# Scores put next to the outputs, and layer-norm rows spread by ScalarE, in a two-FFN attention block

### Which function is being tuned?

```python
x = x + 0.5 * ffn(layernorm(x), W_r, W_k, W_v, mu_r, mu_k)
x = x + attn(layernorm(x), Wq, Wk, Wv, Wg, Wo, gamma, beta)
x = x + 0.5 * ffn(layernorm(x), W_r, W_k, W_v, mu_r, mu_k)

def ffn(x, ...):            # x_prev: x one position earlier in time
    xr = mu_r * x + (1 - mu_r) * x_prev
    xk = mu_k * x + (1 - mu_k) * x_prev
    return sigmoid(xr @ W_r.T) * (square(relu(xk @ W_k.T)) @ W_v.T)

def attn(x, ...):           # per head, over time
    q, k, v, a = x @ Wq.T, x @ Wk.T, x @ Wv.T, sigmoid(x @ Wg.T)
    h = a_t[:, None] * h + k_t[:, None] * v_t[None, :]
    y_t = q_t @ h
    return layernorm(y, gamma, beta) @ Wo.T
```

### What was edited?

Three things are changed. In the attention units the scores of the unit before move from behind Q to behind K, next to the outputs, and on VectorE their mask moves behind `scale_k`. In the FFN steps from the third on (29 rows of layer norm) TensorE's four spreading matmuls are dropped: ScalarE copies each row from PL, or applies the exponential to it, in eight pieces of 32 partitions x 256 columns straight into `nm` and `rs`. The second step (i = 1) has a form of its own: the squares of the third x stand between its relus, and the statistics and the layer norm of that x lie in its R stage. Waits on the counters of ready rows change with this (`row_ops` gives the increments of a row).

```diff
+def row_ops(L):
+    return 8 if lx(2) <= L <= lx(A0) or L > lx(F2 + 1) else 1
...
 # TensorE
             def ffn(i):
                 nxt = i + 1 < NSTEP
                 for m in range(NJ):
                     ffn_k(i, m)
-                    if nxt and m == 0:
+                    if nxt and i != 1 and m == 0:
                         xstats(i + 1)
-                    elif nxt and m == 2:
-                        bcast_mean(lx(i + 1))
-                    elif nxt and m == 4:
-                        bcast_rstd(lx(i + 1))
                 for m in range(NJ):
                     ffn_r(i, m)
+                    if i == 1 and m == 0:
+                        xstats(i + 1)
...
                 proj("Q", N, "wq", t_q)
-                if N >= 1:
-                    scores(N - 1)
                 proj("K", N, "wk", t_kk)
                 if ln:
                     bcast_mean(L)
+                if N >= 1:
+                    scores(N - 1)
                 if N >= 2:
                     outputs(N - 2)
...
 # ScalarE
+            def quad(buf, q, h):
+                return buf[32 * q:32 * q + 32, HW * h:HW * h + HW]
+
+            def ln_square(L):
+                e.wait_ge(t_stat, L + 1)
+                e.activation(msq[:, :], PL[0:64, 0:HW], AF.Square).then_inc(a_sq, 1)
+
+            def ln_spread_mean(h):
+                for q in range(4):
+                    e.copy(quad(nm, q, h), PL[32 * h:32 * h + 32, 0:HW]).then_inc(a_nm, 1)
+
+            def ln_log(L):
+                e.wait_ge(v_var, L + 1)
+                e.activation(msq[:, :], msq[:, :], AF.Ln, bias=epsb[:]).then_inc(a_ln, 1)
+                e.wait_ge(a_ln, L + 1)
+
+            def ln_spread_rstd(h):
+                for q in range(4):
+                    e.activation(quad(rs, q, h), msq[32 * h:32 * h + 32, :], AF.Exp, scale=-0.5).then_inc(a_rs, 1)
...
+            def ffn_second():
+                i, L = 1, lx(2)
+                for m in range(4):
+                    relu(i, m)
+                for m in range(4, NJ):
+                    squares(2, 2 * m - 8)
+                    squares(2, 2 * m - 7)
+                    relu(i, m)
+                e.wait_ge(v_app, 4 * (i + 1))
+                ln_square(L)
+                ln_spread_mean(0)
+                sigmoid(i, 0)
+                ln_spread_mean(1)
+                sigmoid(i, 1)
+                ln_log(L)
+                ln_spread_rstd(0)
+                ln_spread_rstd(1)
+                for m in range(2, NJ):
+                    sigmoid(i, m)
                 for j in range(NJ):
-                    squares(2, j)
+                    squares(3, j)
 
             def ffn(i):
...
                 relu(i, 0)
                 if nxt:
-                    ln_mean(L)
+                    e.wait_ge(v_app, 4 * (i + 1))
+                    ln_square(L)
+                    ln_spread_mean(0)
                 relu(i, 1)
                 if nxt:
-                    ln_rstd(L)
+                    ln_spread_mean(1)
                 relu(i, 2)
                 if nxt:
-                    ln_nm(L, v_app, 4 * (i + 1))
+                    ln_log(L)
+                    ln_spread_rstd(0)
                 relu(i, 3)
-                relu(i, 4)
                 if nxt:
-                    ln_rs(L)
-                for m in range(5, NJ):
+                    ln_spread_rstd(1)
+                for m in range(4, NJ):
                     relu(i, m)
...
 # VectorE
+            def ffn_second():
+                i = 1
+                for j in range(3):
+                    mix_r(i, j)
+                square_k(i, 0)
+                mix_r(i, 3)
+                mix_r(i, 4)
+                square_k(i, 1)
+                mix_r(i, 5)
+                square_k(i, 2)
+                mix_r(i, 6)
+                mix_r(i, 7)
+                u_carry(i + 1)
+                for m in range(3, NJ):
+                    square_k(i, m)
+                var(lx(i + 1))
+                for p in range(4):
+                    x_centre(i + 1, p)
+                ffn_tail(i)
...
-                if N >= 1:
-                    mask_s(N - 1)
                 if j == 2 and a >= 1:
                     var(ly(a - 1))
...
                 scale_k(N)
+                if N >= 1:
+                    mask_s(N - 1)
```

More of the change, by code:

```diff
@@ L81, with rows_done, by_matmul @@
 AU_LAST = [max(n for n in AU.values() if n % 3 == b) // 3 + 1 for b in range(3)]
+def row_ops(L):
+    return 8 if lx(2) <= L <= lx(A0) or L > lx(F2 + 1) else 1
+def rows_done(L):
+    return sum(row_ops(n) for n in range(L + 1))
+def by_matmul(L):
+    return sum(row_ops(n) == 1 for n in range(L + 1))
 def tile(j):
@@ L401, in stats @@
                 if L > 0:
-                    e.wait_ge(a_rs, L)
+                    e.wait_ge(a_rs, rows_done(L - 1))
                 for j in range(NJ):
@@ L426, in bcast_mean @@
             def bcast_mean(L):
-                e.wait_ge(a_ems, L + 1)
+                e.wait_ge(a_ems, by_matmul(L))
                 e.wait_ge(v_var, L + 1)
@@ L431, in bcast_rstd @@
             def bcast_rstd(L):
-                e.wait_ge(a_ep_row, L + 1)
-                e.wait_ge(a_nm, L + 1)
+                e.wait_ge(a_ep_row, by_matmul(L))
+                e.wait_ge(a_nm, rows_done(L))
                 spread(eps_).then_inc(t_fb2, 1)
@@ L522, in ffn @@
                     e.wait_ge(s_betab, 1)
-                    e.wait_ge(a_rs, lx(i + 1) + 1)
+                    e.wait_ge(a_nm, rows_done(lx(i + 1)))
                     for m in range(NJ):
@@ L716, in ln_nm @@
                     e.wait_ge(s_before, before)
-                e.wait_ge(t_fb1, L + 1)
+                e.wait_ge(t_fb1, by_matmul(L))
                 e.copy(nm[:], PL[:, :]).then_inc(a_nm, 1)
             def ln_rs(L):
-                e.wait_ge(t_fb2, L + 1)
+                e.wait_ge(t_fb2, by_matmul(L))
                 e.copy(rs[:], PL[:, :]).then_inc(a_rs, 1)
+            def quad(buf, q, h):
[13 more added lines that the diff above has]
+                    e.activation(quad(rs, q, h), msq[32 * h:32 * h + 32, :], AF.Exp, scale=-0.5).then_inc(a_rs, 1)
             def relu(i, m):
@@ L833, in scalar @@
             ffn_first()
-            for i in range(1, A0):
+            ffn_second()
+            for i in range(2, A0):
                 ffn(i)
@@ L908, in x_centre @@
                 if p == 0:
-                    e.wait_ge(a_nm, lx(i) + 1)
+                    e.wait_ge(a_nm, rows_done(lx(i)))
                 e.tensor_tensor(two(xb, p), two(xb, p), row(nm), ALU.add).then_inc(v_cen, 1)
@@ L917, in u_norm @@
                 if p == 0:
-                    e.wait_ge(a_rs, lx(i) + 1)
+                    e.wait_ge(a_rs, rows_done(lx(i)))
                     if fidx(i) > 0:
@@ L1109, in y_centre @@
                 if p == 0:
-                    e.wait_ge(a_nm, ly(a) + 1)
+                    e.wait_ge(a_nm, rows_done(ly(a)))
                 e.tensor_tensor(two(yraw[a % 2], p), two(yraw[a % 2], p), row(nm), ALU.add).then_inc(v_yc, 1)
@@ L1114, in y_norm @@
                 if p == 0:
-                    e.wait_ge(a_rs, ly(a) + 1)
+                    e.wait_ge(a_rs, rows_done(ly(a)))
                 e.wait_ge(v_yc, 4 * a + p + 1)
```

### What does the profiler show before the change?

The page is one execution under the profiler, slowest core; times in us unless marked ns, Lnnn a source line. Parts: engine busy times, 40 slices in busy tenths (PEclk is TensorE's granted clock), DMA queues, the critical chain, the costliest instruction groups (busy, mean ns, idle before and its releaser), DMA issues.

```text
span 2811.8 us, 53866 instructions; the slowest of 8 cores (2803.6 to 2811.8 us)
## 1 busy us (share of the span) xinstructions
PE 2711.1 (96%) x17375; PEld 1272.9 (45%) x17696; DVE 2089.4 (74%) x3570; ACT 1255.1 (45%) x2498; POOL 218.7 (8%) x365
## 2 busy tenths in 40 slices
PE   6999999999999999999999999999988999999998
PEld 2444444444444444444444444444443444444444
DVE  5777777777577877788877788877776777776774
ACT  3444444344454455544455544455533344444441
POOL 1000000000001101111101111101111000000000
PEclk9999999999999999999999999999999999999999
DMA  9847886585424223333223343223365454454442
GB/s 156 173 102 187 178 163 154 135 165 126 105 31 89 60 67 70 81 89 89 60 67 71 81 89 87 61 66 71 82 173 151 114 126 135 105 133 124 104 136 90
DMA packets 218411, 305.55 MB, mean 109 GB/s; under 512 B 77856, under 2 KB 127008, under 8 KB 217120
## 3 DMA queue, kind: packets, MB, share of 16 engines
q0 software_dynamic: 79632, 134.27, 25.2%
q1 hardware_dynamic: 138512, 167.81, 21.4%
HBM read 243.35 MB, written 109.05 MB: 125 GB/s over the span
## 4 chain that ended last, share of the span: by engine, by line
PE 87%; DVE 6%; issue 4%; DMA 2%; ACT 0%; DVEq 0%; POOL 0%; ACTq 0%; POOLq 0%; SPq 0%
PE P L394 87%; DVE s_xn L971 1%; DVE s_st L1091 1%; DMA s_W_wkf<-wkf 1%; DVE s_hp L1077 1%; DVE s_msq L899 1%; DVE s_xk L934 0%; DVE s_xb L910 0%; DVE s_k L1064 0%; DVE s_xr L938 0%; DMA s_kT<-s_k 0%; DVE s_lam L1047 0%; DMA x<-s_xa 0%; DMA s_xa<-x 0%; DVE s_q L1058 0%
## 5 line engine op out<-in xcount | busy, mean ns | idle before, releaser
L394 PE MATMUL P<-s_xk,s_W_wkf 128*128 128x512 bf16 x1984 | 461.4, 384 | 18.9 <-DMA s_W_wkf<-wkf 6.4
L394 PE MATMUL P<-s_kact,s_W_wvf 128*128 128x512 bf16 x2015 | 447.5, 380 | 10.3 <-DVE s_tr L954 8.2
L394 PE MATMUL P<-s_xr,s_W_wr 128*128 128x512 bf16 x2015 | 446.0, 379 | 2.5 <-DVE s_xr L938 0.6
L729 ACT ACTIVATE s_kr<-P 128x512 bf16<-128x512 f32 x256 | 151.8, 594 | 490.8 <-PE P L394 481.0
L954 DVE SCALAR_TENSOR_TENSOR s_tr<-P,s_s 128x512 bf16<-128x512 f32 x256 | 176.4, 692 | 240.8 <-PE P L394 230.4
L394 PEld LDWEIGHTS P<-s_kact,s_W_wvf 128*128 128x128 bf16 x2048 | 200.4, 98 | 252.0 <-issue 12.3
L394 PEld LDWEIGHTS P<-s_xr,s_W_wr 128*128 128x128 bf16 x2048 | 200.4, 98 | 242.1 <-issue 1.6
L394 PEld LDWEIGHTS P<-s_xk,s_W_wkf 128*128 128x128 bf16 x2048 | 199.6, 99 | 243.8 <-issue 23.3
L1091 DVE TENSOR_TENSOR s_st<-P,s_mask 128x512 bf16<-128x512 f32 x256 | 164.7, 685 | 159.6 <-PE P L394 157.7
L736 ACT ACTIVATE s_s<-P 128x512 bf16<-128x512 f32 x256 | 149.3, 597 | 206.7 <-PE P L394 206.4
L394 PE MATMUL P<-s_xn,s_W_wq 128*128 128x512 bf16 x962 | 233.6, 379 | 8.0 <-issue 5.0
(11 more groups left out here) (96 smaller groups left out, 3259.4 us busy)
## 6 DMA issues: line engine op xcount, KB each, us to landing
s_xres<-x SPq DMA_DIRECT2D x64, 1024.0 KB, 8.2
s_xb<-x POOLq DMA_DIRECT2D x96, 512.0 KB, 9.4
x<-s_xres SPq DMA_DIRECT2D x32, 1024.0 KB, 7.2
s_xa<-x POOLq DMA_DIRECT2D x128, 256.0 KB, 3.6
x<-s_xa POOLq DMA_DIRECT2D x128, 256.0 KB, 3.7
o<-s_xres SPq DMA_DIRECT2D x32, 1024.0 KB, 5.2
s_W_wkf<-wkf POOLq DMA_DIRECT2D x1, 2048.0 KB, 22.4
s_W_wr<-wr POOLq DMA_DIRECT2D x1, 2048.0 KB, 34.1
```

Source lines behind the costliest of these rows:

```text
L394: return e.matmul(*args, skip_group_check=True, **kw)
L729: e.activation(kr[m % 2][:], P[n % 6][:, :], AF.Relu).then_inc(evF[n % 6], 1)
```

### How long did it take before?

| | before |
|---|---|
| time, median of 3 | 2811.89 us |
| the profiled execution: its own time | 2813.35 us |
| its span, slowest core | 2811.8 us (cores 2803.6 to 2811.8) |
| TensorE matmul busy | 2711.1 us (96%) |
| VectorE busy | 2089.4 us (74%) |
| ScalarE busy | 1255.1 us (45%) |
| share of TensorE in the chain that ended last | 87% |
| granted TensorE clock, mean of a core | 0.994 to 0.996 |

### Faster or slower?

The kernel now needs 1.6% less time.

The kernel with the change takes 2765.98 us (median of 4 executions, 2765.06 to 2766.55), against 2811.83 us for the kernel before: a ratio of 0.9838, 95% interval 0.9819 to 0.9858, which is 1.6% or 45.9 us less. The profiled execution took 2765.06 us, its slowest core (4) 2763.2 us.

What follows compares the result with a forecast made beforehand. TensorE was taken to bound the kernel wherever the change acts. FFN rows 12.5, second step 5.5, variance waits 8 and matmul shape 10 sum to 36 us, giving 2776 us, 1.3% faster; range 2764 to 2791 us, 8 times in 10.

Steps and rivals of the forecast that it cites:

- Attention, the variance: Attention: the variance no longer queues on VectorE behind the scores' mask, so the 8.0 us of waits there go.
- Attention, the shape: Attention: one change of matmul shape fewer saves 0 to 0.1 us in 127 units; 10 us taken, least certain term.
- FFN rows: FFN steps: two spreads of two 256-column matmuls leave TensorE, 0.43 us a row, 12.5 us in 29 rows.
- ScalarE, the strongest way to slower: FFN rows: sixteen operations hold up relus, TensorE stands 4.0 us in 29 rows, 2892 us; slower by over 2%: 0.02.
- Second step: Second FFN step: the spread's 3.44 us wait and slow matmuls go, 6.1 us; 5.5 us counted, for late squares.

### Why was the prediction right, and low by a fifth?

The change gains 45.9 us, 2811.8 to 2766.0 us (ratio 0.9838, interval 0.9819 to 0.9858), where 36 us and 2776 us were forecast. **The main cause is TensorE's queue in the attention, 23.4 us of the gain:** 11.4 us from the waits for a variance that VectorE no longer computes behind a mask, and about 11 us from the scores' new place on TensorE, with one change fewer between full and small matmuls in a unit. With these two moves alone the kernel took 2787.0 us, its attention 22.6 us less. The FFN rows that left TensorE and the second step make up nearly all the rest. The time ended inside the forecast range of 2764 to 2791 us, near its low edge.

- **Attention, the variance.** Forecast: the 8.0 us of waits for the variance that the trace printed go. Right in mechanism, too small. With the mask moved on VectorE alone the kernel took 2800.6 us and the attention 11.4 us less. This is the term that was mis-sized: the printed waits count from the modelled end of the matmul before, which lies 0.17 us after the moment at which the next could start, so a wait costs 0.43 us where 0.25 is printed. From start to start the 31 waits were 13.2 us. Some of that is given back in the last two units of a group, above all in the first group, where on core 4 they took 22.2 us in place of 17.2; why was not traced further.
- **Attention, the shape.** Forecast: one change fewer between full and small matmuls saves 0 to 0.1 us in each of 127 units, 10 us in all. Measured: about 11 us. A unit without a row fell from 9.98 to 9.88 us with both moves, and stayed at 9.98 us with the mask moved alone, so the step comes from the order on TensorE. It is 0.10 us in six of the eight units of a group, about 10 us in all 16 groups; the last two units, where TensorE waits in front of K, gained nothing from it in nearly all groups. With the scores between outputs and G, where small matmuls again stand alone, a unit was at 9.99 us, although Q and K ran on without a break (the kernel took 2810.7 us, since its later mask also held up the bank for K). The Trainium skill, "TensorEngine Tiling (Array Packing)", section Key Properties, says that changing the tiling mode drains TensorE. The trace agrees: a block of 64x64 matmuls starts 1.82 us after eight full matmuls begin, a full block after 1.73 us, 0.09 us for the entry. Short matmuls alone do not cost it: the spread's full matmuls of 256 columns also started 1.73 us after K.
- **FFN rows.** Forecast: two pairs of 256-column matmuls a row leave TensorE, 0.43 us, 12.5 us in 29 rows. Measured: 0.53 us, 607.4 to 599.9 us for the first 14 rows. The matmuls are 0.43 of it; the rest was again a wait for the variance, too short for the trace to print. In the kernel before, the timeline of core 4 shows sixteen matmuls in front of the mean's spread taking 3.58 us, and sixteen behind it 3.46 us; the spread starts 0.15 us after VectorE's variance ends (217.87 us), and the same 0.15 us lie between the two in the attention's rows, where the wait is printed:

```profile
214.44 3.63 PE L394 MATMUL P<-s_xk,s_W_wkf 128*128 128x512 bf16 x16
218.02 0.38 PE L394 MATMUL P<-s_ems,s_selr 128*128 128x256 bf16 x2
218.23 3.62 PE L394 MATMUL P<-s_xk,s_W_wkf 128*128 128x512 bf16 x16
221.69 0.38 PE L394 MATMUL P<-s_eps,s_selr 128*128 128x256 bf16 x2
```

```profile
217.44 0.43 DVE L899 TENSOR_TENSOR s_msq<-P,s_msq 64x256 f32<-64x256 f32 x1
```

- **ScalarE, the strongest way to slower.** Forecast: sixteen small operations cost 5.9 us a row and stay off TensorE's path; if they did not, TensorE would stand for 4.0 us in each of 29 rows, 116 us. Measured: 6.5 us, with relus two tiles late, and TensorE at 0.216 us a matmul throughout the K stage: none of it reached the path, and the loss did not come. The six banks were the reason given; no run took banks away, so how near the limit this is stays open.
- **Second step.** Forecast: the mean's spread no longer waits 3.44 us for the variance, nor are the matmuls behind it slow, 5.5 us. Measured: 4.9 us as a median of the cores (48.3 to 43.4 us), 6.7 us between the profiled slowest cores. The forecast took one core's stop and its slow matmuls for the stage; the cores differed before, 45.8 to 50.2 us. On that core the granted clock was 0.66 of 2.4 GHz from 82 to 92 us, during and behind the stop; on core 4 of the kernel with the change, which did not stop, it was 1.00. The late squares cost about 0.4 us: 1.62 us from the statistics to the next R tile, where the later steps have 1.15 to 1.24 us. With the rows spread by ScalarE, an ordinary second step and the attention as before (2797.2 us in all), six cores took 42.7 to 44.2 us, but two took 48.2 and 49.9 us, waiting for x and then at a lower clock. The special form asks for the squares a stage later: with it x landed at 78.0 us on core 4, 3.3 us into the K stage, and TensorE ran on.

Of the 9.3 us gained in the second FFN, 6.6 us lie in its last 14 steps (13 rows at 0.51 us) and 2.7 us in its first two, 114.9 to 112.1 us, where the first FFN's second step comes back in small: before, the mean's spread stood 2.26 us for the variance on core 0, and the sixteen matmuls behind it took 4.88 us in place of 3.46. With the rows spread by ScalarE and the attention as before, these two steps took 112.3 us.

### What carries over to other kernels?

Size a wait on a pipelined TensorE from start to start against the same block unhindered, not from the printed idle time, which here hid 0.17 us each time, and waits of 0.15 and 0.28 us altogether. On a queue that never stops, count changes between full and small matmuls: put small blocks side by side, and look at who consumes them, since with the small block one place further back its consumer held up another bank and the gain was lost. Small spreading work can go to an engine at half load even at over three times its cost there (6.5 us against the 1.9 us of the four operations before), as long as buffers cover the delay, as the six banks are taken to have done here.

### What was not expected of the hardware?

- A copy of 32 x 256 elements took ScalarE 0.38 us, as long as one of 64 x 256 before (0.37 us): halving the partitions saved nothing here.
- A wait of 1.85 us at the start of a stage, with four shorter ones just ahead of it, cost more than itself: the granted clock of that core was 0.80 and 0.86 of 2.4 GHz, as means, in the two stretches of 10 us around and after it, and a run of ten matmuls lasted 4.45 us where ten would last 2.32 us at the upper level. A core with two waits of 0.23 us there stayed at 1.00.
- With the same code the second step took 42.7 to 49.9 us by core when its squares came first and x landed late on two cores; with the change the eight cores are within 0.7 us there (42.7 to 43.4 us).
